# Order of the half-key and half-query drains in the second layer's first stage of an eight-core group-norm and attention kernel

## The chip, the cores and the metric

The kernel runs as one program on the 8 cores of one Trainium2 chip. Each core takes one image of the batch of eight and shares nothing with the others. Cores 0 to 3 are one die, cores 4 to 7 the other. The metric is the device time in microseconds (us) of the slowest core, as the median of several runs.

## The reference, cut to what matters

Two layers of the same form follow each other. The second has its weights laid out differently and multiplies queries and keys by 64^(-1/4) each, which is the same scale.

```
# x: (8, 512, 32, 32), per core 512 channels x 1024 tokens
h    = group_norm(x, 32 groups) * gamma + beta
qkv  = W_qkv @ h + b_qkv              # 1536 x 1024
q, k, v = 8 heads of 64 rows each
attn = softmax(q^T k / 8)             # 1024 x 1024 per head
out  = W_o @ (attn @ v) + b_o
x    = x + out
```

## The kernel before

**Numbers.** All products of float32 values are made from rounded parts. A value is split into a high part (its rounding to fp32r) and a low part (the rest). A projection is three matmuls for each of the four blocks of 128 channels (`three`: high x high, low x high, high x low; line 983), so twelve matmuls of 512 columns for one item of 128 x 512. For queries and keys, ScalarE reads the finished PSUM bank, adds the bias and writes the high part ("hi", `qk_high`, line 623). VectorE then reads the same bank and the high part and writes the low part ("lo", `low`, line 748). ScalarE copies the high part once more to the other 64 partitions ("copy", `qk_copy`, line 631 for queries, 633 for keys).

**Names.** Two heads lie in one item of 128 rows: head `a` of the pair in rows 0 to 63, head `b` in rows 64 to 127. Tokens come in two halves of 512, 0 and 1. A word such as `hk0a` is: the high part (`h`; `c` is the copy, `l` the low part), of the keys (`k`; `q` queries), of token half 0, of head a. `v0` to `v7` are the values of 128 tokens each (`v_sb`, copied from PSUM by ScalarE in line 649). `m0` to `m7` are the row maxima of head 0, 128 queries each: each is two matmuls of TensorE (`k_lh` against `q_hh`, one for each half of the keys, line 1052) and one reduction on VectorE for each of them (line 756). `r0`, `r1` (`mrow`) turn four of the maxima columns each into a row (TensorE line 1058, ScalarE line 651). After m3 and after m7 VectorE joins the halves (`mcol`, line 764).

**The stage.** Each layer begins with a first stage: group norm, then on TensorE the summed items, channel block by channel block. In layer 2 a channel block does, in this order, k0, q0, v0, v1, k1, q1, three matmuls each, so that in the last block k0 is complete first and q1 last. Then TensorE goes through a fixed list:

```
MIX[1] = "v2 m0 v3 m1 m2 v4 m3 m4 v5 m5 m6 m7 v6 r0 v7 r1"
MIX_BANKS = [(W0, W1), (W0, W1), (W2, S0), (W0, W1), (W2, S0), (S1, S2), (W0, W1), (W2, S0)]
SUMMED_BANK: k0 in W2, q0 in S0, v0 in W0, v1 in W1, k1 in S1, q1 in S2
v2, v4, v6 in O1; v3, v5, v7 in O0; r0 in S0; r1 in S1
```

After it come the eight heads, with scores, exponentials and the product with the values, and then the output projection.

**What sets the order.** Nothing is planned at run time. Each engine works through its own list, strictly in order, and counts semaphores. TensorE's list is `MIX`, ScalarE's is `ACT_START[layer]`, VectorE's `DVE_START[layer]`. The waits that matter here are in `fill` and `claim_for` (TensorE):

- the first matmul of m0 to m3 waits for the copies of q0 and k0 (`cq0a`, `ck0a`) and the low part `lk0a`; the second for `ck1a` and `lk1a`. m4 to m7 want `cq1a` besides.
- a matmul that starts a bank waits until the bank's last content is taken: W0 and W1 for the copies of v0 and v1, W2 for both low parts of k0 (`lk0b` is the later), S0 for both of q0 (`lq0b`), and later maxima for the reductions before them; r0 takes S0 after the second reduction of m7.

On ScalarE a "hi" or "v" waits until its item is complete in PSUM, a "copy" waits for its "hi". On VectorE a "lo" waits for its "hi", a reduction for its matmul. The low parts of the queries go to `q_lm`, which only the scores of the heads read.

The functions that build the lists and use them are these (the dump gives what the diff touches and what calls it):

Of the kernel before, what the change touches and what calls it, by code (L numbers as in the profile page):

```python
# [70 lines left out]
def max_pair(head, tile):  # L71
# [9 lines left out]


ACT_START = ["hk0a hk1a hq0a ck0a ck1a cq0a v0 hq1a v1 cq1a v2 hk0b hk1b v3 hq0b hq1b v4 v5 ck0b r0 ck1b cq0b cq1b v6 v7 r1",
             "hk1a hk0a v0 hq0a ck1a v1 ck0a cq0a hq1a cq1a hq0b hk0b v2 hk1b v3 hq1b ck0b cq0b v4 cq1b ck1b v5 v6 r0 v7 r1"]
DVE_START = ["lk0a lk1a m0 lq1a lq0a m1 lk0b lq0b lk1b m2 m3 lq1b m4 m5 m6 m7",
             "lk1a lk0a lq1a lq0a m0 lk0b lq0b m1 lk1b m2 m3 lq1b m4 m5 m6 m7"]


def mixed(layer):
# [1199 lines left out]
```

## Time and profile before

| what | value |
|---|---|
| median of 3 runs (lowest, highest) | 538.02 us (537.43, 540.22) |
| the profiled execution, its own time | 538.69 us |
| its slowest core (2), span | 537.0 us |
| spans of cores 0 to 7 | 533.3, 534.6, 537.0, 534.1, 534.0, 533.2, 534.3, 533.6 us |
| mean granted clock of cores 0 to 7 | 1.000, 1.000, 0.994, 0.999, 1.000, 1.000, 1.000, 0.999 |
| busy on core 2: PE, DVE, ACT, POOL | 527.5, 368.3, 300.4, 257.9 us |

The profile is of core 2 unless said otherwise. PE is TensorE's matmuls, PEld its weight loads, DVE VectorE, ACT ScalarE, POOL GpSimd. Times of day in the rows are microseconds from the span's start. The granted clock is the share of full speed that TensorE was allowed; 1.0 is 2.4 GHz. The device time is 1.7 us more than the slowest core's span. A matmul's duration in the rows (0.39 us) overlaps the next one; what it costs in a row of them is the distance between starts.

### The profile page before, as it was taken

The page shows a single profiled execution, that of the slowest core. Times are in us where ns is not written, and L with a number is a line of the kernel's source. Part 1 is how long each engine was busy: PE and PEld are TensorE (multiplying, and loading weights), DVE is VectorE, ACT ScalarE, POOL GpSimd, SP SyncE. Part 2 cuts the span into 40 slices and gives each one's busy share as a digit, 9 for nine tenths or more (in the row PEclk, how much of TensorE's full clock was granted, in tenths as well). Part 3 has the DMA queues.
Part 4 walks back from the last instruction along what each step waited for, and adds up shares of the span by engine and source line. Part 5 has one row for each costly group of instructions (what it writes and reads, how often), then busy time and mean ns, then how long its engine had stood idle before and what let it go on. Part 6 is the DMA issues. An engine that isn't in the chain of part 4 may idle for free.

```text
span 537.0 us, 6566 instructions; the slowest of 8 cores (533.2 to 537.0 us)
## 1 busy us (share of the span) xinstructions
PE 527.5 (98%) x2325; PEld 329.2 (61%) x2325; DVE 368.3 (69%) x566; ACT 300.4 (56%) x519; POOL 257.9 (48%) x144
## 2 busy tenths in 40 slices
PE   6999999999999999999999899999999999999997
PEld 4478666556655666545788675755565566555466
DVE  4677727776777578858772864487678767874873
ACT  2563759456845775472155746765586558546410
POOL 3620390956197629480061009375908790957000
PEclk9899999999999999999999999999999999999999
DMA  8120010100010100021010001020001000000004
GB/s 225 51 80 0 2 39 11 49 1 20 16 45 5 54 21 0 11 89 41 0 40 0 1 0 39 1 62 0 21 0 60 0 21 2 19 0 21 0 1 156
DMA packets 8960, 16.18 MB, mean 30 GB/s; under 512 B 2144, under 2 KB 5216, under 8 KB 8928
## 3 DMA queue, kind: packets, MB, share of 16 engines
q1 hardware_dynamic: 8784, 15.50, 9.3%
q8 instruction: 19, 0.31, 0.2%
q10 hardware_dynamic: 144, 0.26, 0.1%
q14 instruction: 13, 0.11, 0.1%
HBM read 10.51 MB, written 2.10 MB: 23 GB/s over the span
## 4 chain that ended last, share of the span: by engine, by line
PE 95%; DVE 1%; DMA 1%; ACT 1%; issue 0%; POOL 0%; SPq 0%; POOLq 0%
PE bank L983 30%; PE bank L1170 22%; PE bank L1155 13%; PE bank L1052 12%; PE bank L1160 11%; PE bank L1014 3%; PE bank L1058 2%; DMA x_res<-x 1%; PE bank L1070 1%; DVE q_lm L748 0%; PE bank L1078 0%; PE bank L1064 0%; DVE stats L772 0%; ACT q_hh L623 0%; ACT k_h L623 0%; ACT k_lh L633 0%
## 5 line engine op out<-in xcount | busy, mean ns | idle before, releaser
L756 DVE TENSOR_REDUCE mx<-bank 128x1 f32<-128x512 f32 x256 | 163.7, 683 | 59.3 <-PE bank L1052 55.6
L692 ACT ACTIVATE probs<-bank 128x512 f32<-128x512 f32 x256 | 143.4, 598 | 88.3 <-PE bank L1160 81.9
L565 POOL TENSOR_TENSOR sum_pool<-sum_pool,probs 128x1024 f32<-128x1024 f32 x68 | 162.7, 2393 | 7.3 <-ACT probs L692 2.5
L1170 PE MATMUL bank<-probs,v_sb 128*64 128x512 f32 x512 | 124.4, 605 | 0.0
L565 POOL TENSOR_TENSOR sum_pool<-sum_dve,probs 128x1024 f32<-128x1024 f32 x14 | 33.2, 2371 | 178.7 <-ACT probs L692 165.6
L1155 PE MATMUL bank<-q_hh,k_lh 128*128 128x512 f32 x256 | 107.2, 419 | 0.0
L1160 PE MATMUL bank<-q_lm,k_h 65*128 65x512 f32 x256 | 101.6, 397 | 0.0
L1052 PE MATMUL bank<-k_lh,q_hh 128*128 128x512 f32 x256 | 82.4, 406 | 1.9 <-ACT q_hh L631 1.5
L1155 PEld LDWEIGHTS bank<-q_hh,k_lh 128*128 128x128 f32 x256 | 48.3, 189 | 40.7 <-issue 18.7
L1170 PEld LDWEIGHTS bank<-probs,v_sb 128*64 128x64 f32 x512 | 30.9, 136 | 57.7 <-issue 30.2
L1052 PEld LDWEIGHTS bank<-k_lh,q_hh 128*128 128x128 f32 x256 | 46.7, 190 | 25.0 <-DVE mx L756 11.4
L983 PE MATMUL bank<-h_hi,w_hi 128*128 128x512 f32 x144 | 56.6, 393 | 0.0
L983 PE MATMUL bank<-h_hi,w_lo 128*128 128x512 f32 x144 | 56.3, 391 | 0.0
L983 PE MATMUL bank<-h_lo,w_hi 128*128 128x512 f32 x144 | 56.1, 390 | 0.0
L1160 PEld LDWEIGHTS bank<-q_lm,k_h 65*128 65x128 f32 x256 | 48.5, 189 | 8.9 <-issue 0.6
L525 POOL TENSOR_TENSOR w_lo<-w_stage,w_hi 128x512 fp32r<-128x512 f32 x28 | 38.0, 1378 | 31.3 <-ACT w_hi L589 31.3
L748 DVE SCALAR_TENSOR_TENSOR q_lm<-bank,par,q_hh 64x512 fp32r<-64x512 f32 x32 | 23.8, 748 | 31.2 <-ACT q_hh L623 30.7
L651 ACT ACTIVATE q_lm<-bank 1x512 fp32r<-1x512 f32 x32 | 18.7, 586 | 28.7 <-PE bank L1058 28.4
L884 DVE TENSOR_TENSOR sum_dve<-probs 128x1024 f32<-128x1024 f32 x16 | 19.9, 1245 | 19.2 <-ACT probs L692 19.2
L983 PEld LDWEIGHTS bank<-h_lo,w_hi 128*128 128x128 f32 x144 | 27.0, 188 | 5.9
L983 PEld LDWEIGHTS bank<-h_hi,w_hi 128*128 128x128 f32 x144 | 27.1, 188 | 5.9
L983 PEld LDWEIGHTS bank<-h_hi,w_lo 128*128 128x128 f32 x144 | 27.1, 188 | 5.7
(79 smaller groups left out, 594.9 us busy)
## 6 DMA issues: line engine op xcount, KB each, us to landing
w_stage<-weights SPq DMA_DIRECT2D x15, 512.0 KB, 3.5
recips<-dens SPq DMA_DIRECT2D x96, 32.0 KB, 1.8
y<-x_res SPq DMA_DIRECT2D x8, 256.0 KB, 2.2
x_res<-x SPq DMA_DIRECT2D x3, 512.0 KB, 10.4
sum_pool<-weights SPq DMA_DIRECT2D x1, 512.0 KB, 11.9
x_res<-x ACTq DMA_DIRECT2D x1, 256.0 KB, 5.0
x_res<-x SPq DMA_DIRECT2D x1, 256.0 KB, 4.8
par<-params SPq DMA_DIRECT2D x1, 28.0 KB, 7.0
```

The costliest lines, as they stand in the source:

```text
L525: gp.tensor_tensor(w_lo[:, slot, half_of(n)], landing(chunk)[:, half_of(n)], w_hi[:, slot, half_of(n)].bitcast(F32), ALU.subtract).then_in ...
L565: gp.tensor_tensor(sum_pool[:, :], (sum_dve if first else sum_pool)[:, :], probs_of(layer, h, tile)[:, :], ALU.add).then_inc(adds_pool, 1)
L651: sc.activation(q_lm[STACK[a]][D:D + 1, half_of(n)], ps[0:1, :], ACT.Copy, scale=-1.0).then_inc(act_drained, 1)
L692: sc.activation(probs_of(layer, h, j)[:, half_of(n)], bank[SCORE_BANKS[g % 3]][:, :], ACT.Exp, scale=SCALE).then_inc(exps_done, 1)
L748: v.scalar_tensor_tensor(out=out, in0=ps[rows, :], scalar=bias, in1=hi.bitcast(F32), op0=ALU.add, op1=ALU.subtract).then_inc(dve_drained, 1)
L756: v.reduce_max(mx[:, t, n:n + 1], ps[:, :], axis=AX.X).then_inc(dve_drained, 1)
L884: v.tensor_tensor(sum_dve[:, :], so_far[:, :], probs_of(layer, h, tile)[:, :], ALU.add).then_inc(adds_dve, 1)
L983: done = mm(out, a, b, start=(first and i == 0), stop=(last and i == 2))
L1052: mm(out[:, :], q_hh[s][:, t * P:(t + 1) * P], k_lh[s][:, half_of(half)], start=True, stop=True).then_inc(filled_dve, 1)
L1155: mm(out, k_lh[s][:, keys], q_hh[s][:, half], start=True, stop=False)
L1160: mm(out, k_h1[s][:, keys], q_lm[s][:, half], start=False, stop=True).then_inc(scores_made, 1)
L1170: done = mm(o_ps[h % 2][rows_of(half), :], v_sb[:, j, h * D:(h + 1) * D], probs_of(layer, h, j)[:, half_of(half)], start=(j == 0), stop=(j ...
```

## The change

Two lists of the second layer are reordered: ScalarE's and VectorE's of its first stage. TensorE's list, the banks and every operation stay as they are. On ScalarE the first seven entries before were `hk1a hk0a v0 hq0a ck1a v1 ck0a`. After, the high parts of k0 and q0 and the copy of k0 come first, `hk1a` and `ck1a` stand behind v1, and `hk0b` comes ahead of `hq0b`. On VectorE `lk0a lq0a` come first, then `lk1a`, and `lq1a` stands behind m0 instead of in front of it.

```diff
 ACT_START = ["hk0a hk1a hq0a ck0a ck1a cq0a v0 hq1a v1 cq1a v2 hk0b hk1b v3 hq0b hq1b v4 v5 ck0b r0 ck1b cq0b cq1b v6 v7 r1",
-             "hk1a hk0a v0 hq0a ck1a v1 ck0a cq0a hq1a cq1a hq0b hk0b v2 hk1b v3 hq1b ck0b cq0b v4 cq1b ck1b v5 v6 r0 v7 r1"]
+             "hk0a hq0a ck0a v0 cq0a v1 hk1a ck1a hq1a cq1a hk0b hq0b v2 hk1b v3 hq1b ck0b cq0b v4 cq1b ck1b v5 v6 r0 v7 r1"]
 DVE_START = ["lk0a lk1a m0 lq1a lq0a m1 lk0b lq0b lk1b m2 m3 lq1b m4 m5 m6 m7",
-             "lk1a lk0a lq1a lq0a m0 lk0b lq0b m1 lk1b m2 m3 lq1b m4 m5 m6 m7"]
+             "lk0a lq0a lk1a m0 lq1a lk0b lq0b m1 lk1b m2 m3 lq1b m4 m5 m6 m7"]
```

## Rows read from the trace of the kernel before

**Rows 1.** Waits of PE over the span, core 2: total us, times, longest

```profile
PE bank L1123 <- DVE h_lo L917: 1.5, 1, 1.5
PE bank L1052 <- ACT q_hh L631: 1.5, 1, 1.5
...
PE bank L1052 <- DVE q_lm L748: 0.3, 1, 0.3
PE bank L1052 <- DVE k_lh L748: 0.2, 1, 0.2
```

**Rows 2.** Stretches, core 2: length, busy (instructions) by engine, granted clock, DMA share

```profile
287.00:316.00 29.00, 27.07 (x122) 21.34 (x121) 16.72 (x27) 14.83 (x25) 0.00 (x0) 1.00 0.00 1
316.00:520.00 204.00, 204.00 (x917) 119.55 (x917) 143.69 (x201) 120.55 (x215) 110.83 (x51) 1.00 0.06 16
```

**Rows 3.** Timeline of PE, core 2: start, length, operation, idle before

```profile
288.85 0.39 PE L983 MATMUL bank<-h_lo,w_hi 128*128 128x512 f32 x1
...
291.56 0.39 PE L983 MATMUL bank<-h_lo,w_hi 128*128 128x512 f32 x1
...
294.96 0.39 PE L983 MATMUL bank<-w_hi,h_lo 128*128 128x512 f32 x1
296.81 0.70 PE L1052 MATMUL bank<-k_lh,q_hh 128*128 128x512 f32 x2 [1.46 <-ACT q_hh L631]
297.35 0.39 PE L983 MATMUL bank<-w_hi,h_hi 128*128 128x512 f32 x1
...
300.08 0.63 PE L1052 MATMUL bank<-k_lh,q_hh 128*128 128x512 f32 x2
300.89 0.51 PE L1052 MATMUL bank<-k_lh,q_hh 128*128 128x512 f32 x1 [0.18 <-DVE k_lh L748]
301.68 0.50 PE L1052 MATMUL bank<-k_lh,q_hh 128*128 128x512 f32 x1 [0.28 <-DVE q_lm L748]
302.01 0.39 PE L983 MATMUL bank<-w_hi,h_hi 128*128 128x512 f32 x1
...
312.21 0.39 PE L983 MATMUL bank<-w_hi,h_lo 128*128 128x512 f32 x1
312.52 0.40 PE L1058 MATMUL bank<-ident_r,mcol 128*1 128x128 f32 x4
```

**Rows 4.** Timeline of ACT, core 2, the same stage

```profile
291.99 1.25 ACT L623 ACTIVATE k_h<-bank,par 64x512 fp32r<-64x512 f32 x2 [5.23 <-PE bank L983]
...
293.61 0.69 ACT L623 ACTIVATE q_hh<-bank,par 64x512 fp32r<-64x512 f32 x1
294.32 0.62 ACT L633 CAST k_lh<-k_h 64x512 fp32r<-64x512 f32 x1
294.97 0.59 ACT L649 COPY v_sb<-bank 128x512 f32<-128x512 f32 x1
295.58 0.62 ACT L633 CAST k_lh<-k_h 64x512 fp32r<-64x512 f32 x1
296.10 0.61 ACT L631 CAST q_hh<-q_hh 64x512 fp32r<-64x512 f32 x1
```

**Rows 5.** Timeline of DVE, core 2, the same stage

```profile
292.71 1.40 DVE L748 SCALAR_TENSOR_TENSOR k_lh<-bank,par,k_h 64x512 fp32r<-64x512 f32 x2 [5.16 <-ACT k_h L623]
297.45 1.40 DVE L748 SCALAR_TENSOR_TENSOR q_lm<-bank,par,q_hh 64x512 fp32r<-64x512 f32 x2 [3.34 <-ACT q_hh L623]
298.78 1.27 DVE L756 TENSOR_REDUCE mx<-bank 128x1 f32<-128x512 f32 x2
300.08 0.75 DVE L748 SCALAR_TENSOR_TENSOR k_lh<-bank,par,k_h 64x512 fp32r<-64x512 f32 x1
300.87 0.76 DVE L748 SCALAR_TENSOR_TENSOR q_lm<-bank,par,q_hh 64x512 fp32r<-64x512 f32 x1
301.65 1.29 DVE L756 TENSOR_REDUCE mx<-bank 128x1 f32<-128x512 f32 x2
...
307.46 5.00 DVE L756 TENSOR_REDUCE mx<-bank 128x1 f32<-128x512 f32 x8
```

**Rows 6.** Timeline of PE on another core (0): its wait at m0

```profile
293.10 0.70 PE L1052 MATMUL bank<-k_lh,q_hh 128*128 128x512 f32 x2 [1.46 <-ACT q_hh L631]
```

**Rows 7.** A stretch of the first stage of layer 1, core 2, columns as in rows 2

```profile
12.00:25.00 13.00, 13.00 (x31) 6.50 (x32) 7.10 (x25) 7.90 (x12) 7.16 (x8) 0.76 0.24 83
```

## The prediction, made before the changed kernel ran

> **What bounds the kernel now.** I read the busy times first, then TensorE's waits, then the stretches, then the timelines of the three engines in the changed stage. TensorE bounds the kernel. Its waits over the whole span are short, and three of the seven rows of that view have line 1052, the maxima of the first stage [rows 1]. All three fall between 287 and 316 us; from 316 to 520 us, eight heads long, TensorE is busy 204.00 of 204.00 us [rows 2]. So what the change gives or takes before 316 us arrives at the end undiminished, if nothing in the heads is tied to something else than TensorE's own progress, and only TensorE's gaps can be won.
>
> How large are they? In a run of full-rate matmuls the starts are 0.227 us apart (twelve from 297.35 to 300.08) [rows 3]. v2 issues its last matmul at 294.96, so m0 could start at 295.19. It starts at 296.81, and v3 at 297.35 where 295.64 was possible: 1.71 us lost. (The bracket of that row says 1.46, since it counts from the matmul's modelled end.) The four matmuls of m1 and m2 should take 0.91 us, and take 1.93, from 300.08 to 302.01: 1.02 us lost, in the waits at 300.89 and 301.68. Before r0, 312.52 stands where 312.44 was possible: 0.08 us. Together 2.81 us. Core 0 shows the same wait of 1.46 us at m0 [rows 6], so it is no trait of the slowest core.
>
> **What is late in each gap.** m0 waits for ScalarE: `cq0a`, at 296.10, ends at 296.71, and the matmul starts 0.10 later [rows 3, 4]. ScalarE had stood idle for 5.23 us until k1 was complete at 291.99, because its list begins with `hk1a` [rows 4]. k1's last matmul starts at 291.56, so an item can be read 0.43 us after its last matmul's start. k0's last matmul starts at 288.85: k0 could be read from 289.28. The two gaps at m2 wait for VectorE: `lk0b` ends at 300.83 and `lq0b` at 301.63, and the matmuls start 0.06 and 0.05 later [rows 3, 5]. VectorE stood idle too, until 292.71 and again 3.34 us until 297.45, and then it is busy in one piece until m7 ends at 312.46.
>
> **The new lists, worked out.** The five items from k0 to k1 are complete 0.68 us apart (288.85 to 291.56 is four steps): k0 289.28, q0 289.95, v0 290.63, v1 291.31, k1 291.99 [rows 3, 4]. ScalarE's distances between starts, from rows 4: behind a "hi" 0.71 (293.61 to 294.32), behind a copy of keys before a v 0.65, behind a v 0.61, two copies 0.52. I take 0.71 behind each "hi", 0.65 behind each copy, 0.61 behind each v, the upper value of each kind. That gives `hk0a` 289.28, `hq0a` 289.99, `ck0a` 290.70, v0 291.35, `cq0a` 291.96 (ends 292.57), v1 292.61 (ends 293.20), `hk1a` 293.22 (ends 293.91), `ck1a` 293.93 (ends 294.55), `hq1a` 294.58, `cq1a` 295.29, `hk0b` 295.94, `hq0b` 296.65 (ends 297.34), v2 297.36, `hk1b` 297.97 (ends 298.66).
> VectorE takes `lk0a` at 290.00 and `lq0a` at 290.71, both early, and `lk1a` when `hk1a` is done: 293.94, ends 294.69 with the 0.75 us of such an instruction [rows 5].
>
> *The wait at m0.* TensorE, ready at 295.19, finds `ck0a`, `cq0a`, `lk0a` and v0's bank done. For the second matmul, at 295.41, it needs `ck1a` (294.55), `lk1a` (294.69) and v1 (293.20). The latest has 0.7 us in hand. m0 starts at 295.19 and v3 at 295.64. Gain 1.71. Moving `hk1a` back by six places costs nothing because this slack covers it; with the slack gone, each us would be one of TensorE's.
>
> *The waits at m2.* VectorE begins m0's reductions once the bank is filled, 295.62. From there its list runs without a pause, at the distances of rows 5: two reductions before a "lo" 1.30 (298.78 to 300.08), a "lo" before the next instruction 0.79 and 0.78. `lq1a` 296.92, `lk0b` 297.70, `lq0b` 298.49 (ends 299.25), m1 299.27. Its "hi"s are there (`hk0b` 296.63, `hq0b` 297.34). TensorE comes to m1 at 298.36 and to m2 at 298.82, when `lk0b` has been done for 0.36 us: that wait goes. The second matmul of m2, due at 299.04, waits for `lq0b` until 299.30, and v4 starts 0.33 later (as 301.68 to 302.01) at 299.63. It was 302.01: gain 2.38 so far, 0.67 of it here. What is late next is the same bank, S0, because VectorE is now held up only by TensorE's m0 and by its own work.
>
> Here the order of VectorE's list could matter beyond the sum. Two "lo"s of head a take 1.40 us together, so their starts are about 0.65 us apart, while 0.79 us lie between `lk0b` and `lq0b` of head b [rows 5]. The Trainium skill (VectorE: DVE Perf Modes, section Two Vector instructions with no wait between them) says why: an instruction whose operands begin in another quadrant of 32 partitions than the last one's is held until all earlier ones have finished. By that rule `lq1a`, whose operands all begin in quadrant 0, is not held behind m0, and `lk0b` is held behind it; m0 to `lk0b` would be 2.05 us instead of 2.08. The sum by the rule would be a gain greater by 0.03 us.
>
> *r0 at the end of the stage.* From v4 to r0 TensorE has 10.43 us of work (302.01 to 312.44) and would reach r0 at 310.06 [rows 3]. r0 takes m7's bank and so waits for VectorE. VectorE went from m1 to m7's end in 10.81 us (301.65 to 312.46) [rows 5]. From 299.27 that is 310.08. m3's first bank, with v4's twelve matmuls behind 299.63, is filled at 302.78, some 0.1 us after VectorE wants it: 310.18, and r0 at 310.24, 0.06 later as before. So 0.1 of the 2.38 us is given back, and VectorE, whose one piece of work loses only `lq0a`, is what bounds the last part. Gain at r0: 312.52 - 310.24 = **2.28 us**.
>
> *Nothing else moves.* The number of instructions is the same on each engine; no DMA is issued or passed over, SP and POOL have no work in this stage (POOL busy 0.00 in it) [rows 2]. `hq0b` behind `hk0b` serves the order in which VectorE takes them. The low parts of the queries that now come later or earlier are read only by the scores, behind 316 us.
>
> **The sum.** 538.69 - 2.28 = 536.4 us against the profiled execution's own time. The median of before lies 0.67 lower, so the predicted median is 538.02 - 2.28 = **535.7 us**, 0.42% less. That is below what a measurement of this kernel can tell from no change, about 0.5% or 2.7 us.
>
> **The rivals.**
> (a) *The forecast*, between 1.9 and 2.5 us. For it: the same gap on another core [rows 6], and releases within 0.1 us of the ends named. Bounds: with ScalarE's shortest distance (0.52) everywhere it changes nothing, since TensorE is not ready before 295.19; without VectorE's limit at r0 it is 2.38 + 0.08 = 2.46. Chance 0.70.
> (b) *Half is given back*: `lk1a` or `ck1a`, now late in ScalarE's list, comes after 295.41. The chain from k0 to `ck1a` is eight instructions in 5.3 us; it would have to lose 0.7 us to begin to show. If it lost 1.7 us, m0's second matmul, m1 and all behind it start 1 us later and the gain is 1.3 us: 536.7. Against it: I took the long distances. Chance 0.10.
> (c) *The whole 2.81 us and more*, if VectorE runs ahead of its distances (`lq0b` before 299.04): 535.2 or less. For it only the 0.65 us between instructions of head a. Chance 0.05.
> (d) *No change*: the stage ends 2.3 us earlier and the heads wait for it. Their loads and GpSimd's splits would have to be tied to time. Against it: TensorE has no wait in 204 us [rows 2], which leaves no hint of a waiting resource just under the surface, but does not show its slack either. 538.0. Chance 0.09.
> (e) *Slower*: `hk1a` as seventh entry. The place is m0's second matmul, which before started at about 297.04. It decides from the point where `lk1a` ends later than that, 2.35 us after my 294.69, so where the eight instructions take 7.6 us instead of 5.3, through ScalarE's and VectorE's reads of PSUM colliding with TensorE's writes at full rate. At 3 us more over that point, 541. Against it: before, the same instructions ran beside the same matmuls and lasted 0.69 and 0.75 us [rows 4, 5]. Chance 0.06.
>
> **How the numbers follow.** The case of the forecast alone is 535.5 to 536.1 around a fixed before. But the slowest core of a run is made elsewhere: core 2 was granted 0.76 of the clock from 12 to 25 us, in layer 1 [rows 7], and its span is 2.4 us above the next core's. The three times of before lie from 537.43 to 540.22. Less 2.28 these are 535.2 and 537.9. The range is 534.6 to 538.1: below, the whole 2.81 of (c) off the lowest time; above, case (d). Faster by over 0.5% needs 2.7 us: (c), and a quarter to a third of (a), by that scatter: 0.25. Slower by over 0.5%: (e) and no more, 0.06. Within 0.5%: 0.69.
>
> **What would show it.** In the changed profile: ScalarE's idle time before the first "hi" falls from 5.23 to about 2.5 us; no wait of TensorE behind ScalarE at m0; one wait of about 0.26 us at m2 instead of two; VectorE's idle times lie ahead of `lk1a` (2.5 us) and of m0 (0.9 us) and no longer ahead of `lq1a` (3.34 us); from v2's last matmul to r0's first it takes 15.3 us instead of 17.6; and behind it 204 us of heads without a wait. Wrong would be a new wait on `ck1a` or `lk1a` at m0, a wait in the heads that wasn't there, or a VectorE that ends m7 later than 310.2.

## The result, and the profile after

The changed kernel takes 535.50 us in the median of 14 runs, the kernel before 537.82 us in 14 runs beside them. The ratio is 0.9956, 95% interval 0.9944 to 0.9968: 2.4 us less, 1.7 to 3.0. Two of the runs before (569.01 and 586.03 us) are of a slower state that executions of any of these kernels can fall into, and the ratios here leave such runs out. The profiled execution took 534.33 us, with spans of 530.7 to 532.6 us. Core 6 is the slowest of it and the one shown.

TensorE's waits over the span. Those with line 1052 in [rows 1] are gone, and no row has come in their place. One short wait is left that this view does not list; it is read from the timeline below.

```profile
PE bank L1123 <- DVE h_lo L917: 1.5, 1, 1.5
PE bank L1093 <- DVE spread_sq L787: 1.1, 1, 1.1
PE bank L1014 <- DVE probs L810: 0.9, 1, 0.9
```

Two stretches with the columns of [rows 2]: the stage, in which TensorE is now busy 25.00 of 25.00 us, and the heads, as full as before.

```profile
287.00:312.00 25.00, 25.00 (x116) 20.03 (x114) 16.82 (x27) 15.83 (x26) 0.00 (x0) 1.00 0.00 1
312.00:516.00 204.00, 204.00 (x917) 119.72 (x916) 143.98 (x202) 120.62 (x215) 110.81 (x51) 1.00 0.06 16
```

TensorE's timeline, which answers to [rows 3]. The cores' spans differ before this stage, so I count from v2's last matmul: 292.57 here, 294.96 there.

```profile
292.57 0.39 PE L983 MATMUL bank<-w_hi,h_lo 128*128 128x512 f32 x1
292.80 0.62 PE L1052 MATMUL bank<-k_lh,q_hh 128*128 128x512 f32 x2
293.25 0.39 PE L983 MATMUL bank<-w_hi,h_hi 128*128 128x512 f32 x1
...
295.97 1.32 PE L1052 MATMUL bank<-k_lh,q_hh 128*128 128x512 f32 x4
297.13 0.40 PE L983 MATMUL bank<-w_hi,h_hi 128*128 128x512 f32 x1
...
307.70 0.40 PE L1058 MATMUL bank<-ident_r,mcol 128*1 128x128 f32 x4
```

m0 starts 0.23 us behind v2 (1.85 before), v3 at +0.68 (2.39), v4 at +4.56 (7.05), r0 at +15.13 (17.56). The four maxima of m1 and m2 still take 1.16 us (295.97 to 297.13) where four matmuls at full rate take 0.91. That wait of 0.25 us has no bracket of its own, since it lies inside a merged row.

ScalarE, which answers to [rows 4]: idle 2.54 us instead of 5.23, and k0 and q0 first.

```profile
286.88 0.69 ACT L623 ACTIVATE k_h<-bank,par 64x512 fp32r<-64x512 f32 x1 [2.54 <-PE bank L983]
287.56 0.69 ACT L623 ACTIVATE q_hh<-bank,par 64x512 fp32r<-64x512 f32 x1
288.27 0.62 ACT L633 CAST k_lh<-k_h 64x512 fp32r<-64x512 f32 x1
288.92 0.59 ACT L649 COPY v_sb<-bank 128x512 f32<-128x512 f32 x1
289.53 0.62 ACT L631 CAST q_hh<-q_hh 64x512 fp32r<-64x512 f32 x1
290.17 0.59 ACT L649 COPY v_sb<-bank 128x512 f32<-128x512 f32 x1
290.65 0.68 ACT L623 ACTIVATE k_h<-bank,par 64x512 fp32r<-64x512 f32 x1
291.37 0.62 ACT L633 CAST k_lh<-k_h 64x512 fp32r<-64x512 f32 x1
```

VectorE, which answers to [rows 5]. It waits for `hk1a` and for m0's matmul, and from 293.23 it has one pause of 0.18 us.

```profile
291.37 0.74 DVE L748 SCALAR_TENSOR_TENSOR k_lh<-bank,par,k_h 64x512 fp32r<-64x512 f32 x1 [2.34 <-ACT k_h L623]
293.23 1.29 DVE L756 TENSOR_REDUCE mx<-bank 128x1 f32<-128x512 f32 x2 [1.11 <-PE bank L1052]
294.43 0.73 DVE L748 SCALAR_TENSOR_TENSOR q_lm<-bank,par,q_hh 64x512 fp32r<-64x512 f32 x1
295.20 0.75 DVE L748 SCALAR_TENSOR_TENSOR k_lh<-bank,par,k_h 64x512 fp32r<-64x512 f32 x1
295.98 0.76 DVE L748 SCALAR_TENSOR_TENSOR q_lm<-bank,par,q_hh 64x512 fp32r<-64x512 f32 x1
296.77 1.29 DVE L756 TENSOR_REDUCE mx<-bank 128x1 f32<-128x512 f32 x2
...
300.34 1.29 DVE L756 TENSOR_REDUCE mx<-bank 128x1 f32<-128x512 f32 x2 [0.18 <-PE bank L1052]
...
302.64 5.00 DVE L756 TENSOR_REDUCE mx<-bank 128x1 f32<-128x512 f32 x8
```

The same reading on all eight cores of each kernel gives a sharper measure than the run times, for it leaves out what happens in layer 1. Below, "stage" is the time from v2's last matmul to r0's first, median over the cores. Before: 17.60 us (17.56 to 17.63). After: 15.09 (15.08 to 15.13). The difference is 2.51 us. From r0 to the end it is 224.4 us (median) before and 224.5 after: nothing is given back in the heads. On single cores it varies more: it is 224.91 on core 6 and 225.08 on core 7 of the changed kernel. But TensorE's last matmul ends 221.2 us behind r0 on every core of both kernels (221.15 to 221.25), so what is longer there comes after the last matmul.

The two profiled executions differ by more than the stage, 538.69 less 534.33. On their slowest cores 2.43 us of the difference lie in the stage and 2.39 ahead of it (v2's last matmul comes at 294.96 us in the one and at 292.57 in the other), of which core 6's longer end takes 0.46 back. What lies ahead of the stage is not the change's.

### The profile page after: what moved, and what is told of

Same layout as the page of the kernel before. It is cut to its first block, busy times and chain, and to the rows that moved or that the text cites. A ratio compares the mean times of both kernels' runs of the same rounds, so it can differ in the third digit from the quotient of the medians.

```text
span 532.6 us, 6566 instructions; the slowest of 8 cores (530.7 to 532.6 us)
## 1 busy us (share of the span) xinstructions
PE 525.3 (99%) x2325; PEld 328.6 (62%) x2325; DVE 368.5 (69%) x566; ACT 300.7 (56%) x519; POOL 257.9 (48%) x144
## 4 chain that ended last, share of the span: by engine, by line
PE 97%; DMA 1%; DVE 1%; issue 0%; POOL 0%; SPq 0%; POOLq 0%
PE bank L983 31%; PE bank L1170 22%; PE bank L1155 13%; PE bank L1052 12%; PE bank L1160 11%; PE bank L1014 3%; PE bank L1058 2%; PE bank L1070 1%; DMA x_res<-x 1%; PE bank L1078 0%; PE bank L1064 0%; DVE stats L772 0%; PE bank L1093 0%; DVE x_res L824 0%; PE bank L1086 0%
```

## The experiments

Each is the changed kernel with other orders. The diffs are against the lists of the change, cut to the words that move. Ratios are against the kernel before on the same chip: ScalarE's list alone, VectorE's list alone, two places and the first run of four places share one set of its runs (median 539.64 us); the changed kernel again and the two with q1 share one (537.43); three places and the second run of four places one (537.44). Medians of different sets are not compared.

| kernel | v3 at | v4 at | stage | r0 to end | time, us | ratio (95%) |
|---|---|---|---|---|---|---|
| before | 2.39 | 7.06 | 17.60 | 224.4 | | 1 |
| changed, again | 0.68 | 4.56 | 15.09 | 224.5 | 534.52 | 0.9951 (0.9932 to 0.9969) |
| ScalarE's list alone | 0.89 | 4.72 | 15.26 | 224.5 | 537.04 | 0.9943 (0.9923 to 0.9963) |
| VectorE's list alone | 2.40 | 6.50 | 17.04 | 224.5 | 539.44 | 0.9986 (0.9973 to 0.9999) |
| k1 two places later | 1.54 | 5.21 | 15.72 | 224.9 | 538.03 | 0.9964 (0.9947 to 0.9982) |
| three places later | 2.11 | 5.77 | 16.28 | 224.5 | 535.50 | 0.9965 (0.9945 to 0.9985) |
| four places later | 2.91 | 8.16 | 18.67 (17.04 to 18.80) | 224.7 | 540.48 | 1.0008 (0.9993 to 1.0023) |
| four places, again | 2.90 | 6.56 | 17.08 (17.07 to 18.66) | 224.4 | 537.79 | 1.0014 (0.9994 to 1.0034) |
| q1 early | 0.68 | 4.31 | 14.81 | 224.5 | 534.70 | 0.9949 (0.9933 to 0.9965) |
| q1 late | 0.68 | 4.31 | 15.34 | 224.6 | 535.14 | 0.9959 (0.9944 to 0.9974) |

v3 and v4 are the starts behind v2's last matmul, all medians over eight cores. The time from r0 to the end is over 224.8 us on twelve single cores of the four runs that share the first set (four of them in the kernel two places later, hence its 224.9). On each of them the granted clock fell to 0.81 for 4.7 to 7.1 us during the last matmuls of the kernel, for instance on core 3 of two places later from 526 to 530 us. That is over 200 us behind the changed stage.

**ScalarE's list alone.** VectorE's list is the one of before.

```diff
-"lk0a lq0a lk1a m0 lq1a lk0b lq0b m1 ..."
+"lk1a lk0a lq1a lq0a m0 lk0b lq0b m1 ..."
```

> ScalarE's new list with VectorE's old one. My theory (ScalarE's late start on k1 made the gap at m0, VectorE's list only places the rest): VectorE now waits for hk1a before lk1a and lk0a, so m0 starts about 0.2 us late instead of 1.6; the stage from v2's last matmul to r0's first takes 15.4 to 15.6 us, where the kernel before took 17.6 and the changed kernel 15.1. Gain over before 2.1 us (ratio 0.996). Rival (both lists are needed for the gain at m0): a gain under 1 us.

The stage takes 15.26 us, 2.34 less than before and 0.17 more than with both lists. The rival that both are needed falls. The ratio's interval is too wide to tell it from the changed kernel; the stage tells it on all eight cores (15.24 to 15.30). The expected 15.4 to 15.6 was 0.15 too long: m0 starts at +0.34, where I had 0.44 or so.

**VectorE's list alone.** ScalarE's list is the one of before.

```diff
-"hk0a hq0a ck0a v0 cq0a v1 hk1a ck1a hq1a cq1a hk0b hq0b v2 ..."
+"hk1a hk0a v0 hq0a ck1a v1 ck0a cq0a hq1a cq1a hq0b hk0b v2 ..."
```

> VectorE's new list with ScalarE's old one. My theory: m0 still waits for the copy of q0, 1.6 us, but VectorE takes m0 before lq1a and is at the low parts for m2 earlier, so only the gaps at m2 shrink; the stage takes 16.7 to 17.0 us, gain 0.6 to 0.9 us. Rival (VectorE's list makes the gain): 1.5 us or more. Rival (it needs ScalarE's list to work at all): no gain or a loss.

TensorE on core 6 of this kernel: the wait at m0 is whole, and of those at m2 one is left.

```profile
297.80 0.70 PE L1052 MATMUL bank<-k_lh,q_hh 128*128 128x512 f32 x2 [1.47 <-ACT q_hh L631]
...
301.09 0.84 PE L1052 MATMUL bank<-k_lh,q_hh 128*128 128x512 f32 x3
302.10 0.50 PE L1052 MATMUL bank<-k_lh,q_hh 128*128 128x512 f32 x1 [0.17 <-DVE q_lm L748]
```

The stage is 17.04 us, 0.56 shorter than before: a narrow miss, for I had 17.0 at most and a gain of 0.6 at least. The 2.34 and 0.56 of the two lists add up to 2.90, more than the 2.51 of both: each takes some of the same wait at m2 (from v3 to v4 it is 3.83 us with ScalarE's list alone, 4.10 with VectorE's alone, 3.88 with both and 4.67 before).

**k1 two places later.**

```diff
-"... v1 hk1a ck1a hq1a cq1a hk0b hq0b v2 ..."
+"... v1 hk0b hq0b hk1a ck1a hq1a cq1a v2 ..."
```

> The changed kernel with hk1a and ck1a moved back behind hk0b and hq0b, 1.4 us later on ScalarE. By my theory lk1a has 0.9 us in hand at m0, so a wait of 0.5 to 0.6 us comes up at m0's second matmul, and because lk0b and lq0b are no later, the wait at m2 (0.25 us) goes; the stage takes 15.3 to 15.5 us, 0.2 to 0.4 us more than the changed kernel. Rival (every us of wait at m0 reaches the end): 0.55 us more or above. Rival (no slack at all at m0): 1.4 us more.

On core 3 a wait of TensorE behind `lk1a` comes up:

```profile
294.86 0.47 PE L1052 MATMUL bank<-k_lh,q_hh 128*128 128x512 f32 x1 [0.63 <-DVE k_lh L748]
```

v3 starts 0.86 later, v4 0.65, r0 0.63. So the structure is as expected (0.2 is won back at m2), and the size is not: the stage is 0.63 longer, not 0.2 to 0.4. By its number that is the rival's 0.55 or more; by its course it is not, for m0's second matmul starts 0.79 later and v3 0.86, and not all of that reaches r0. `lk1a` ends 1.55 us later than in the changed kernel by the two traces, not 1.4, and m0's second matmul starts 0.15 behind it (294.71 to 294.86 on core 3), not 0.05.

**k1 three places later.**

```diff
-"... v1 hk1a ck1a hq1a cq1a hk0b hq0b v2 ..."
+"... v1 hk0b hq0b hq1a hk1a ck1a cq1a v2 ..."
```

> The changed kernel with hk1a and ck1a behind hk0b, hq0b and hq1a, 2.1 us later on ScalarE. From the run two places late (wait 0.63 us at m0's second matmul, stage 15.72 us) and four places late (wait 1.98 us): a wait of 1.3 us there and a stage of 16.3 to 16.5 us where the granted clock stays at 1.00. If a wait of TensorE of this length too is followed by a lower granted clock on some cores, those cores show 17.9 us or more.

```profile
293.23 0.47 PE L1052 MATMUL bank<-k_lh,q_hh 128*128 128x512 f32 x1 [1.20 <-DVE k_lh L748]
```

That is core 0; the bracket says 1.20 or 1.19 on all eight cores, and the stage takes 16.26 to 16.30 us, at or just under the low end of what was expected. No core shows the longer one.

**k1 four places later**, run in two sets.

```diff
-"... v1 hk1a ck1a hq1a cq1a hk0b hq0b v2 ..."
+"... v1 hk0b hq0b hq1a cq1a hk1a ck1a v2 ..."
```

> The changed kernel with hk1a and ck1a moved back behind hk0b, hq0b, hq1a and cq1a, 2.8 us later on ScalarE. By my theory m0's second matmul waits about 1.9 us, VectorE's whole list shifts by about 1.6 us behind it, and the stage takes 16.6 to 16.9 us, 1.5 to 1.8 us more than the changed kernel, and all of it is in the end time (the time from r0 to the end stays at 224.4 to 224.5 us). Rival (the heads absorb what the stage loses): the time from r0 to the end is shorter by a part of it.

> The kernel four places late once more. If the lower granted clock behind the wait of 1.98 us comes from the wait, it is there again on some of the cores, which then take 18.6 to 18.8 us for the stage, the others 17.05. If it was an accident of one execution, all eight cores show 17.05 us and the time is 0.4% under the kernel before.

Three cores of the first execution take 17.05 us, five take 18.67 to 18.80. Both miss the 16.6 to 16.9 that I expected of the first run: the wait is 1.98 and not 1.9, the stage of the three cores is 1.96 longer than the changed kernel's and not 1.8 at most, and of the five I had foreseen nothing. Core 7 is one of the five; its timeline of TensorE:

```profile
298.63 0.47 PE L1052 MATMUL bank<-k_lh,q_hh 128*128 128x512 f32 x1 [1.98 <-DVE k_lh L748]
298.94 0.53 PE L983 MATMUL bank<-w_hi,h_hi 128*128 128x512 f32 x1
299.27 0.63 PE L983 MATMUL bank<-w_lo,h_hi 128*128 128x512 f32 x1
299.70 0.63 PE L983 MATMUL bank<-w_hi,h_lo 128*128 128x512 f32 x1
...
302.58 0.40 PE L983 MATMUL bank<-w_hi,h_hi 128*128 128x512 f32 x1
```

Its stretches, columns as in [rows 2]:

```profile
294.00:298.00 4.00, 2.65 (x12) 1.88 (x10) 0.26 (x1) 3.83 (x7) 0.00 (x0) 1.00 0.00 0
298.00:302.00 4.00, 3.37 (x9) 2.67 (x10) 3.88 (x6) 1.63 (x3) 0.00 (x0) 0.63 0.00 0
302.00:306.00 4.00, 4.00 (x18) 3.26 (x17) 2.28 (x5) 2.44 (x4) 0.00 (x0) 0.94 0.00 0
```

And the stretches around the same wait (its matmul starts at 296.16) on core 2, one of the three:

```profile
294.00:298.00 4.00, 2.02 (x9) 1.59 (x9) 2.67 (x4) 3.10 (x5) 0.00 (x0) 1.00 0.00 0
298.00:302.00 4.00, 4.00 (x19) 3.30 (x19) 3.84 (x7) 2.51 (x4) 0.00 (x0) 1.00 0.00 0
```

Behind the wait of 1.98 us the matmuls of core 7 start 0.43 us apart instead of 0.227, with a granted clock of 0.63 over four microseconds, that is for part of them the level of 1.2 GHz. It costs 18.67 - 17.05 = 1.6 us. In the second execution, on another chip, two of eight cores show it (18.66), six take 17.07 or 17.08. So it comes with that wait, on some cores in one execution and on others in the next. Behind the 1.20 us of three places, and behind the 1.46 or 1.47 of the kernel before and of VectorE's list alone, all eight cores stay at the short time. What decides between two cores with the same wait stays open.

The runs without a profile bear it out, by their cores' mean granted clocks. Core 2 of the second execution lost clock nowhere else but at the very end, and its mean is 0.996. On that chip 41 of 80 cores of the kernel four places later are at 0.997 or less, against 8 of 80 of three places later and 19 of 136 of the kernel before; and in each of its ten runs the slowest core, which is the metric, is one of them. (The cores of the other kernels may have lost it elsewhere, as core 2 of before did in layer 1 [rows 7]: none of their profiled cores has a lower clock in this stage.) That fits the times: both ratios are a little above 1, and not to be told from it, though the stage without the lower clock is 0.55 us shorter than before. Of the rival that the heads absorb a loss nothing is seen: from r0 to the end no row is shorter than before's 224.4 us.

**q1 early.** A try at the 0.25 us left at m2, by filling VectorE's idle time ahead of m0.

```diff
-"... v1 hk1a ck1a hq1a cq1a hk0b ..."
-"lk0a lq0a lk1a m0 lq1a lk0b lq0b m1 ..."
+"... v1 hk1a hq1a ck1a cq1a hk0b ..."
+"lk0a lq0a lk1a lq1a m0 lk0b lq0b m1 ..."
```

> The changed kernel with ScalarE's hq1a ahead of ck1a and VectorE's lq1a ahead of m0 instead of behind it, so that it fills VectorE's idle time there. My theory (VectorE sets the wait at m2 and r0's start): the wait of 0.25 us at m2 goes, r0 comes at TensorE's own pace or 0.1 us behind it, the stage takes 14.75 to 14.85 us against 15.1 in the changed kernel: 0.3 us less. Rival (TensorE alone sets the stage once m0's wait is gone): 15.1 us as before. Rival (lq1a delays m0's reductions): 15.2 us or more.

14.81 us on all eight cores (14.81 to 14.82), 0.28 less than the changed kernel and 2.79 less than before. VectorE on core 7 takes `lq1a` 0.67 behind `lk1a` and still waits for m0:

```profile
291.19 0.74 DVE L748 SCALAR_TENSOR_TENSOR k_lh<-bank,par,k_h 64x512 fp32r<-64x512 f32 x1 [2.35 <-ACT k_h L623]
291.86 0.73 DVE L748 SCALAR_TENSOR_TENSOR q_lm<-bank,par,q_hh 64x512 fp32r<-64x512 f32 x1
293.05 1.29 DVE L756 TENSOR_REDUCE mx<-bank 128x1 f32<-128x512 f32 x2 [0.46 <-PE bank L1052]
294.37 0.75 DVE L748 SCALAR_TENSOR_TENSOR k_lh<-bank,par,k_h 64x512 fp32r<-64x512 f32 x1
```

In run times it is not to be told from the changed kernel beside it (534.70 and 534.52 us). 0.28 us is 0.05%.

**q1 late.**

```diff
-"lk0a lq0a lk1a m0 lq1a lk0b lq0b m1 lk1b ..."
+"lk0a lq0a lk1a m0 lk0b lq0b m1 lq1a lk1b ..."
```

> The changed kernel with VectorE's lq1a behind m1 instead of in front of lk0b. My theory: the wait at m2 goes as in the run with lq1a ahead of m0, but VectorE's total work up to m7 stays, so r0 waits for it; the stage takes 14.9 to 15.0 us. Rival (only the wait at m2 counts): 14.8 us.

A miss: 15.34, longer than the changed kernel, and outside both what I expected and the rival. The wait at m2 goes (v4 at +4.31), but a larger one takes its place at m3 and m4. On core 3 their four matmuls take 1.37 us (299.22 to 300.59) instead of 0.91:

```profile
299.22 1.53 PE L1052 MATMUL bank<-k_lh,q_hh 128*128 128x512 f32 x4
300.59 0.40 PE L983 MATMUL bank<-w_hi,h_hi 128*128 128x512 f32 x1
```

m4 needs the banks of m2, and `lq1a` now stands ahead of m2's reductions. I had followed that list to r0 without asking at m4.

**The changed kernel again.**

> The changed kernel once more, on the chip of the two variants beside it: 15.1 us from v2's last matmul to r0, 224.4 to 224.5 us from r0 to the end, ratio to before 0.995 to 0.997.

15.09 us and 0.9951, as expected.

## Why the prediction was right

535.7 us was forecast, 0.42% less; 535.50 and 0.44% were measured. That the two agree to 0.2 us is in part luck: the median of before came out 0.2 lower than the one I started from, and the stage gained 0.23 us more than my 2.28. With 14 runs of each kernel the interval (0.9944 to 0.9968) also tells the gain from no change, which I had thought below what can be told. Step by step:

*The wait at m0.* v3 was to start 0.68 behind v2's last matmul (295.64 less 294.96), and does on all cores. The experiments show the cause: ScalarE's list alone brings 2.34 of 2.51 us, and with k1 put back step by step the wait returns, behind `lk1a`.

*The slack at m0.* I had 0.7 us in hand. In the trace `lk1a` ends at 292.11 and the second matmul starts at about 293.02, 0.9 in hand. ScalarE's list went faster than my upper values: v1 to `hk1a` 0.48 instead of 0.61.

*The waits at m2.* v4 was forecast at +4.67 and comes at +4.56. The mis-sized term is m0 to `lk0b` on VectorE: 2.08 forecast, 1.97 measured (293.23 to 295.20). m0 to `lq1a` takes 1.20 us and not the 1.30 that I took from m0 to `lk0b` of before: `lq1a` starts 0.09 before m0's row ends (294.43 and 294.52), while in q1 early `lk0b`, which reads its bank 64 rows down, starts 0.03 after it (294.37 and 294.34). The Trainium skill (VectorE: DVE Perf Modes, section Two Vector instructions with no wait between them) says that an instruction whose operands begin in another quadrant is held until the earlier ones have finished, and this trace agrees. I had priced the difference at 0.03 us; it is 0.11.

*VectorE's limit at r0.* r0 was forecast at +15.28, and is at +15.09 (core 6: 15.13). VectorE does set it: m7 ends at 307.64, and r0 starts 0.06 later. But m1 to m7's end took 10.87 us instead of the 10.91 of my sum: the pause at m3 adds 0.06 us to before's 10.81, and not 0.1 (its bracket says 0.18, which is not all lost). So the gain at r0 is 2.51 us by the medians over the cores, not 2.28. Of the 0.23 between them 0.11 is the term above, 0.04 this one, and 0.04 each come from core 6 of after (15.13 where the median is 15.09) and core 2 of before (17.56 where it is 17.60).

*Nothing behind it.* From r0 to the end it took 224.4 us before and 224.5 after by the medians over the cores, with the last matmul 221.2 us behind r0 in both, and no variant, longer or shorter in the stage, took less. Rival (d) falls with that.

*The rivals.* (a) was bounded by 1.9 and 2.5 us; the two cores shown give 2.43, the medians over the cores 2.51, just past that bound. (c) wanted `lq0b` done before m2's second matmul is due. On core 6 that was due at 296.65 and `lq0b` ended at 296.74, so the wait stayed; only q1 early, which ends it, comes to (c)'s 2.8 us. (b) and (e) had the right place, m0's second matmul behind `lk1a`, and (b) too big a price in one respect: part of a delay there is won back at m2. (e) named a wrong point of decision. I had put it where `lk1a` ends later than the old start of that matmul. Four places later it is past that point (v3 at +2.91 against +2.39), and the stage is still 0.55 shorter than before on the cores with the full clock, since no wait is left at m2: v4 starts 3.63 to 3.67 behind v3, TensorE's own pace (2.73 and 0.91), where before it was 4.67. `lq0a` is done long before, and `lq1a` no longer stands ahead of m0's reductions. What makes the stage longer than before, on 7 of 16 cores, is another thing, which none of my rivals had: the lower clock behind a wait of 1.98 us.

## What to carry to other kernels

An engine that works through a fixed list should take items in the order in which their producer completes them, unless the consumer's wait says otherwise. ScalarE stood idle for 2.7 us of finished work here because its list began with the fifth item to be complete. Where several engines share a stage, follow each list to the last bank that it frees, every step of it: q1 late failed at a bank two items further than the one it was made for. And read a small gain from the timeline on all cores: the stage gave 17.60 against 15.09 us, each within 0.07 over the cores, where 14 runs of each kernel gave 2.4 us with an interval 1.3 us wide.

## What the runs showed of the hardware

A wait of TensorE of 1.98 us in a stage otherwise full was followed by a stretch at the lower clock (1.2 GHz) on 5 of 8 cores in one execution and on 2 of 8 in another, on another chip. Its cost, 1.6 us, is four fifths of the wait itself. Behind waits of 1.46 us (16 cores of two kernels) and 1.20 us (8 cores) none showed it.

How soon VectorE starts an instruction behind the one before goes with the rows in which operands begin. From the second of two reductions to the next low part it takes 0.60 or 0.61 us where that one is `lq1a` behind m0, which reads from row 0 on as the low part before it did, and 0.70 or 0.71 us where it is `lk0b`, which reads from row 64 on. It is 0.71 us also for `lq1a` behind m1 in q1 late, where the low part before it was `lq0b`, which reads from row 64 on.
